# A two-layer graph network: the neighbour weights of its first layer are applied before or after the adjacency product

## The diff under test

The second pass no longer multiplies the adjacency with `x1 @ w_neigh_0.T`, but with `x1` itself, split under the constant scale 2^12. For each group the result is copied from PSUM to SBUF by ScalarE (`copy_neigh`), multiplied with the neighbour weights as one 512-column product into bank 0, and then summed as before. The load of the weights for the norm bound and the bound itself are gone. Chunk positions, the held blocks' schedule, PSUM banks and the order of the programs differ as shown.

```diff
-C_STATS, C_STD, C_NORM, C_TURN, C_COPY, C_SMALL, C_SPLIT, C_SELF, C_COPY_RT = 0, 1, 1, 2, 3, 4, 5, 6, 7
-HELD_CHUNKS = {1: {6: 1}, 2: {0: 1, 3: 1, 6: 2}, 3: {0: 2, 3: 1, 6: 1, 7: 1}, 4: {0: 2, 3: 1, 6: 1, 7: 1},
-               5: {0: 2, 3: 1, 6: 1, 7: 1}, 6: {0: 2, 3: 1, 6: 1, 7: 1}, 7: {0: 2, 3: 1, 6: 1}}
+C_STATS, C_STD, C_NORM, C_SPLIT, C_TURN, C_COPY, C_SELF, C_COPY_RT = 0, 1, 1, 2, 2, 3, 4, 5
+HELD_CHUNKS = {1: {4: 1, 6: 1}, 2: {1: 1, 4: 1, 5: 1, 7: 1}, 3: {0: 1, 2: 1, 4: 1, 5: 1, 7: 1},
+               4: {0: 1, 2: 1, 4: 1, 5: 1, 7: 1}, 5: {0: 1, 2: 1, 4: 1, 5: 1, 7: 1},
+               6: {0: 1, 2: 1, 4: 1, 5: 1, 7: 1}, 7: {0: 1, 2: 1, 4: 1, 5: 1, 7: 1}}
 LAST = GROUPS - 1
 SPLIT_EXP = 14
+X1_SCALE = 2.0 ** 12
...
-        MA, MB = 2, 1
+        MA, MB, MC = 2, 1, 0
         def acc_bank(g):
-            return 3 + g if g < HELD else (0, 3, 4)[g - HELD]
-        P3_BANKS = (5, 6, 7, 0)
+            return 3 + g if g < HELD else 3 + g - HELD
+        P3_BANKS = (6, 7, 3, 4)
         g1 = xparts[:].bitcast(F32)
         hidden_t = (turned[:], junk[:].bitcast(F32))
+        neigh_t = tuple(stage[:, SLOTS - 1, k * GW:(k + 1) * GW].bitcast(F32) for k in range(2))
...
-            act.wait_ge(wn0_in, 16)
-            nc.scalar.activation(turned[:, D:2 * D], turned[:, 0:D], ACT.Square, accum_out=peaks[:, 15:16]).then_inc(act_chain, 1)
-            act.wait_ge(act_chain, 1)
-            nc.scalar.activation(bound[:, 1:2], peaks[:, 15:16], ACT.Sqrt, scale=float(D)).then_inc(bound_ready, 1)
...
-            def split_g0(s):
-                act.wait_ge(g0_done, s + 1)
-                nc.scalar.activation(gparts[:, s * GT:(s + 1) * GT, 0:D], ps[:, MA, :].rearrange("p (t d) -> p t d", t=GT),
-                                     ACT.Copy, scale=scale[:, 1:2]).then_inc(g0_hi, 1)
+            def split_x1(s):
+                act.wait_ge(x1_ready, s + 1)
+                nc.scalar.activation(x1parts[:, s * GT:(s + 1) * GT, 0:D], rows[:, s * GT:(s + 1) * GT, :],
+                                     ACT.Copy, scale=X1_SCALE).then_inc(x1_hi, 1)
             def copy_rt(s):
                 act.wait_ge(rt_done, s + 1)
                 act.wait_ge(x1_stored, 16 * (s + 1))
+                act.wait_ge(x1_lo, s + 1)
...
+                        if c == C_SPLIT:
+                            split_x1(s - 1)
                         if c == C_COPY:
                             copy_x1t(s - 1)
-                        if c == C_SPLIT:
-                            split_g0(s - 1)
...
+            split_x1(GROUPS - 1)
             copy_x1t(GROUPS - 1)
-            split_g0(GROUPS - 1)
             copy_rt(GROUPS - 1)
+            def copy_neigh(g):
+                act.wait_ge(pass2_done, g + 1)
+                if g == 0:
+                    act.wait_ge(checked, NCHUNK)
+                    act.wait_ge(cast_dve, NCHUNK)
+                if g >= 2:
+                    act.wait_ge(nb_done, g - 1)
+                nc.scalar.activation(neigh_t[g % 2], ps[:, acc_bank(g), :], ACT.Copy).then_inc(neigh_ready, 1)
...
-            relu_h1(0)
-            for g in range(1, LAST):
+            copy_neigh(0)
+            copy_neigh(1)
+            for g in range(HELD):
                 relu_h1(g)
-                copy_g1(g - 1)
-            copy_g1(LAST - 1)
+                if g + 2 < HELD:
+                    copy_neigh(g + 2)
+                if g:
+                    copy_g1(g - 1)
+            copy_g1(HELD - 1)
+            for g in range(HELD, LAST):
+                copy_neigh(g)
+                relu_h1(g)
+                copy_g1(g)
             act.wait_ge(scale_ready, 2)
-            act.wait_ge(checked, NCHUNK)
-            act.wait_ge(cast_dve, NCHUNK)
             for g in range(LAST):
+                if g == HELD:
+                    copy_neigh(LAST)
                 split_g1(g, 2)
             relu_h1(LAST)
             copy_g1(LAST)
...
-            def neighbour_product0(s):
+            def neighbour_product0(g):
+                pe.wait_ge(neigh_ready, g + 1)
+                if g == 0:
+                    pe.wait_ge(pass1_read, GROUPS)
+                else:
+                    pe.wait_ge(h1_summed, g)
+                pe.matmul(ps[:, MC, :], wn0t_sb[:], neigh_t[g % 2], start=True, stop=True).then_inc(nb_done, 1)
+            def self_product0(s):
                 pe.wait_ge(x1t_ready, s + 1)
                 if s == 0:
                     pe.wait_ge(w_in, 16 * 3)
-                for t in range(GT):
-                    mm = pe.matmul(ps[:, MA, t * P:(t + 1) * P], turned[:, t * P:(t + 1) * P], wn0t_sb[:],
-                                   start=True, stop=True)
-                mm.then_inc(g0_done, 1)
-            def self_product0(s):
-                pe.wait_ge(g0_lo, s + 1)
                 pe.matmul(ps[:, MA, :], ws0t_sb[:], turned[:], start=True, stop=True).then_inc(rt_done, 1)
             def pass2_block(g, jg):
-                pe.wait_ge(g0_lo, jg + 1)
+                pe.wait_ge(x1_lo, jg + 1)
                 first = held_first[g] == (g, jg) if g < HELD else jg == 0
                 last = held_last[g] == (g, jg) if g < HELD else jg == GROUPS - 1
                 for j in range(jg * GT, (jg + 1) * GT):
                     for part in range(2):
-                        mm = pe.matmul(ps[:, acc_bank(g), :], gparts[:, j, part * D:(part + 1) * D], a8[:, g, j, :],
+                        mm = pe.matmul(ps[:, acc_bank(g), :], x1parts[:, j, part * D:(part + 1) * D], a8[:, g, j, :],
...
-            pe.wait_ge(bound_ready, 1)
-            turn_peaks((0, 1), 1)
-            spread_peaks(2, 1)
+            turn_peaks((0,), 1)
+            spread_peaks(1, 1)
             for s in range(GROUPS):
                 for c in range(CHUNKS):
                     pass1_chunk(s, c)
                     if s and c == C_TURN:
                         turn_x1(s - 1)
-                    if s and c == C_SMALL:
-                        neighbour_product0(s - 1)
                     if s and c == C_SELF:
                         self_product0(s - 1)
             ready = [b for b in held_rest if b[1] < GROUPS - 1]
-            third = -(-len(ready) // 3)
-            for b in ready[:third]:
-                pass2_block(*b)
+            half = -(-len(ready) // 2)
             turn_x1(GROUPS - 1)
-            for b in ready[third:2 * third]:
-                pass2_block(*b)
-            neighbour_product0(GROUPS - 1)
-            for b in ready[2 * third:]:
+            for b in ready[:half]:
                 pass2_block(*b)
             self_product0(GROUPS - 1)
-            for g in range(GROUPS):
-                if g < HELD:
-                    pass2_block(g, GROUPS - 1)
-                    if g >= 2:
-                        small_products1(g - 2)
-                    continue
-                if g == HELD:
-                    pe.wait_ge(pass1_read, GROUPS)
-                else:
-                    pe.wait_ge(h1_summed, g - HELD)
+            for b in ready[half:]:
+                pass2_block(*b)
+            for g in range(HELD):
+                pass2_block(g, GROUPS - 1)
+                if g >= 1:
+                    neighbour_product0(g - 1)
+                if g >= 2:
+                    small_products1(g - 2)
+            for g in range(HELD, GROUPS):
+                pe.wait_ge(neigh_ready, g - HELD + 1)
                 for jg in range(GROUPS):
                     pass2_block(g, jg)
-                    if g == HELD and jg == 0:
+                    if jg == 0:
+                        neighbour_product0(g - 1)
+                    if g == HELD and jg == 1:
                         small_products1(g - 2)
-                    if jg == (2 if g == HELD else 0):
+                    if jg == 2:
                         small_products1(g - 1)
-                    if g == LAST and jg == 3:
+                    if g == LAST and jg == 4:
                         pe.wait_ge(g1_copied, LAST)
                         turn_peaks((2, 4), 3)
...
-                    if g == LAST and jg == 4:
+                    if g == LAST and jg == 5:
                         pe.wait_ge(u_copied, LAST)
                         spread_peaks(1, 2)
             most, rest = range(0, LAST * GT), range(LAST * GT, TILES)
-            pe.wait_ge(h1_summed, LAST)
+            pe.wait_ge(neigh_ready, LAST)
             pass3_part(0, most, 0)
+            neighbour_product0(LAST)
+            pass3_part(1, most, 0)
             small_products1(LAST)
-            pass3_part(1, most, 0)
+            pass3_part(2, most, 0)
             pe.wait_ge(g1_copied, GROUPS)
             turn_peaks((3,), 4)
-            pass3_part(2, most, 0)
+            pass3_part(3, most, 0)
             pe.wait_ge(u_copied, GROUPS)
             spread_peaks(1, 3)
-            pass3_part(3, most, 0)
             for t in range(4):
                 pass3_part(t, rest, 1).then_inc(pass3_done, 1)
             for t in range(4, TILES):
...
-            def split_g0_lo(s):
```

(44 more changed lines are left out.)

## The computation

```python
x1 = layernorm(x + (x + A @ x))
h  = relu(x1 @ w_self_0.T + (A @ x1) @ w_neigh_0.T)
u  = relu(h @ w_self_1.T + (A @ h) @ w_neigh_1.T)
out = layernorm(x1 + u)
```

## The kernel as it stood

| what | value |
|---|---|
| time, median of 3 runs (range) | 418.33 us (417.19 to 418.47) |
| profiled execution, span | 417.4 us |
| TensorE products busy | 378.7 us (91%) |
| VectorE busy | 256.8 us (62%) |
| ScalarE busy | 142.9 us (34%) |
| TensorE idle before its first product (the norm bound of the weights, L299, released it) | 12.4 us |
| TensorE idle before first-pass products (L447), all | 18.2 us |
| from 60 to 100 us: TensorE busy, DMA | 35.08 us, 312 GB/s |
| from 100 to 140 us: TensorE busy, DMA | 39.24 us, 356 GB/s |
| from 140 to 180 us: TensorE busy, DMA | 40.00 us, 336 GB/s |
| from 215 to 235 us: TensorE busy | 19.93 us |
| from 235 to 300 us: TensorE busy | 64.38 us |
| from 300 to 410 us: TensorE busy | 109.70 us |

### Profiler output for the unedited kernel

How to read it: one execution, slowest core, us unless ns; L and a number is a source line. 1 busy time by engine, 2 the same in 40 slices (tenths; PEclk the granted TensorE clock), 3 DMA queues, 4 the chain that set the end, 5 groups by cost and what they waited for, 6 DMA issues and landing times.

```text
span 417.4 us, 7310 instructions
## 1 busy us (share of the span) xinstructions
PE 378.7 (91%) x2816; PEld 281.4 (67%) x2816; DVE 256.8 (62%) x794; ACT 142.9 (34%) x165; POOL 0.9 (0%) x8
## 2 busy tenths in 40 slices
PE   0295888798999999999999999999999999999993
PEld 0174666566768576776865575544778888888882
DVE  3777769449576676857762350112639987777775
ACT  1856456445555645556441230111401110000000
POOL 0000000000000000000000000000000000000000
PEclk9999899989999999999999999999999999999998
DMA  9999899987989979898830000000312001000000
GB/s 246 361 357 350 320 386 342 330 306 237 403 315 359 416 256 398 318 368 363 307 122 25 2 1 2 0 0 2 100 40 64 27 25 28 27 5 23 27 28 27
DMA packets 23538, 76.30 MB, mean 183 GB/s; under 512 B 1488, under 2 KB 14288, under 8 KB 15312
## 3 DMA queue, kind: packets, MB, share of 16 engines
q1 hardware_dynamic: 19280, 73.73, 48.1%
q10 hardware_dynamic: 4224, 2.10, 1.7%
HBM read 71.63 MB, written 4.19 MB: 182 GB/s over the span
## 4 chain that ended last, share of the span: by engine, by line
PE 66%; DMA 17%; DVE 12%; issue 2%; ACT 2%; SPq 1%; DVEq 0%
PE ps L557 27%; PE ps L483 20%; DMA stage<-in_adj_t 16%; PE ps L447 12%; DVE junk L636 5%; PE ps L500 4%; DMA turned<-in_wn 1%; PE ps L474 1%; DVE rows L677 1%; SPq L227 1%; PE ps L467 1%; DVE stats L653 1%; ACT a L305 1%; DVE a L642 1%; DVE rows L649 1%
## 5 line engine op out<-in xcount | busy, mean ns | idle before, releaser
L447 PE MATMUL ps<-xparts,a 128*128 128x256 f16 x1024 | 124.1, 280 | 18.2 <-ACT a L305 9.5
L447 PEld LDWEIGHTS ps<-xparts,a 128*128 128x128 fp8e4 x1024 | 101.7, 100 | 41.8 <-ACT a L305 13.7
L483 PE MATMUL ps<-a,gparts 128*128 128x512 fp8e4 x512 | 117.2, 381 | 0.0
L305 ACT ACTIVATE a<-stage 128x1536 fp8e4<-128x1536 int32 x64 | 94.7, 1481 | 61.9 <-DMA stage<-in_adj_t 61.8
L557 PE MATMUL ps<-stage,a 128*128 128x256 f16 x1024 | 112.6, 273 | 0.3 <-DVE rows L790 0.3
L557 PEld LDWEIGHTS ps<-stage,a 128*128 128x128 fp8e4 x1024 | 99.9, 98 | 12.6 <-DVE rows L790 0.6
L483 PEld LDWEIGHTS ps<-a,gparts 128*128 128x128 f16 x512 | 50.1, 98 | 56.3 <-issue 4.2
L636 DVE CUSTOM_DVE_ANT_0 junk<-stage 128x1024 bf16<-128x1024 uint32 x64 | 78.0, 1219 | 0.0
L790 DVE SCALAR_TENSOR_TENSOR rows<-ps,inv,rows 128x128 f32<-128x128 f32 x128 | 44.6, 349 | 18.1 <-PE ps L557 18.0
L642 DVE CAST a<-stage 128x512 fp8e4<-128x512 int32 x64 | 27.0, 422 | 42.0 <-DMA stage<-in_adj_t 41.6
L402 ACT ACTIVATE std<-mv,cols 128x1 f32<-128x1 f32 x32 | 9.4, 295 | 95.3 <-DVE mv L803 95.3
(11 more groups left out here) (61 smaller groups left out, 195.3 us busy)
## 6 DMA issues: line engine op xcount, KB each, us to landing
stage<-in_adj_t SPq DMA_DIRECT2D x64, 1024.0 KB, 7.0
rows<-in_x SPq DMA_DIRECT2D x4, 512.0 KB, 5.8
x_dram<-rows ACTq DMA_DIRECT2D x8, 256.0 KB, 11.8
out<-rows SPq DMA_DIRECT2D x7, 256.0 KB, 2.3
out<-rows SPq DMA_DIRECT2D x4, 64.0 KB, 1.5
w1t_sb<-in_w_t SPq DMA_DIRECT2D x1, 128.0 KB, 9.8
turned<-in_wn SPq DMA_DIRECT2D x1, 64.0 KB, 5.7
wn0t_sb<-in_wn_t SPq DMA_DIRECT2D x1, 64.0 KB, 10.1
```

Source lines behind the costliest of these rows:

```text
L305: nc.scalar.activation(a8[:, g, c * GT:c * GT + ACT_TILES, :], stage[:, n % SLOTS, 0:ACT_TILES * GW].rearrange("p (t i) -> p t i", t=ACT_T ...
L447: mm = pe.matmul(sums1[:, t, :], a8[:, s, j, t * P:(t + 1) * P], xparts[:, j, :], start=(j == 0 and t % 2 == 0), stop=(j == TILES - 1), sk ...
L483: mm = pe.matmul(ps[:, acc_bank(g), :], gparts[:, j, part * D:(part + 1) * D], a8[:, g, j, :], start=(first and j == jg * GT and part == 0 ...
```

## Timing with the edit

Slower: a run takes 8.6% more time than it did.

| | before | changed |
|---|---|---|
| time, median (range), 4 runs each | 417.76 us (416.94 to 418.47) | 455.14 us (449.74 to 461.86) |
| ratio, 95% interval | 1 | 1.0864 (1.0807 to 1.0921) |

The kernel became 37 us slower, where 9 us were forecast, and the time lies far outside the range of 422 to 431 us. The profiled execution of the changed kernel took 461.86 us (span 460.1 us), the longest of its four and 6.7 us over their median, and the ratios here leave out executions like it that are more than 1.5% above the fastest of their kernel.

A forecast was written before the change was run, and what follows sets the result against it. It took TensorE to bound the kernel most of the time, so added idle counts. Terms: 418.3 - 0.8 + 5.1 + 1.0 + 0.6 + 2.4 + 1.0 = 427.6 us; it predicted 427.3 us, 422 to 431.

The forecast's parts named there:

- the one on the first pass: First pass: the adjacency stream runs at 336 GB/s of at most some 356, so lighter groups soon wait for data, +1 us.
- Its stream figure: First pass: the adjacency stream, running at 336 GB/s, can reach at most some 356 GB/s.
- the seven neighbour products that leave the first pass: First pass, in the case for about 416 us: seven moved products make it 6.2 us shorter; chance of faster 0.07.
- the wide neighbour products: Behind each second-pass group: eight wide weight products take about 8.3 us, against 8.4 us before, so the work is the same.
- The idle ahead of the last turning: After the last first-pass product: rows are turned before the held blocks run, so VectorE's normalising is no longer filled, +5.1 us.
- The wait for the last scale's split: After the last scale is spread: products needing its split follow at once, no longer under a third-pass part, +2.4 us.
- the waits for the layer-product bank: Held groups: ScalarE copies the next neighbour sum before the layer product whose bank is awaited, twice about 0.5 us, +1.0.
- the 0.6 us for the last splits: Third pass: one block fewer lies between it and the scale, so its first tile waits for the last splits, +0.6.
- The start: Kernel start: the wait for the weight norm and one small product go, -0.8 us.

## Afterwards

### Why the prediction was right in direction and wrong in size

The prediction said 427.3 us (422 to 431) and slower (its terms add up to 427.6 us); the change gave 455.14 us against 417.76 us before.

**The main cause was not in the sum.** The change moved ScalarE's copy of the self product from chunk 7 to chunk 5 of a group. That copy overwrites the normalised rows and waits until they are stored, and the store, issued at chunk 3 as before, took 10 to 13.5 us to land beside the adjacency stream. Before, the copy came four chunks (12 us) behind the issue and waited 1.9 us in the whole kernel; now it came two chunks behind and waited 40.5 us. ScalarE also casts the chunks, so casts, loads and TensorE stopped: against the kernel with the copy alone put back, TensorE's idle time ahead of first-pass products was 43.0 us instead of 15.6 us. With the copy alone put back at chunk 7 the changed kernel took 424.86 us; with the copy left at chunk 5, its wait gone and the store issued behind it (which stores other values) it took 428.63 us. So 27 to 30 of the 37 us come from this wait, with what it did to the clock.

The page of the profile of the kernel before had the warning: its row for the store says 11.8 us from issue to landing. In the diff the copy's number goes from 7 to 5 and the store's stays at 3, so the distance fell from 12.4 to 6.2 us, from just above the landing to half of it.

```profile
x_dram<-rows ACTq DMA_DIRECT2D x8, 256.0 KB, 11.8
```

**The step that failed** is the one on the first pass: it treated that pass as a balance of TensorE's work and the stream's rate ("lighter groups there soon wait for data: +1 us"). It put ScalarE's waits at the new chunk positions at nothing, without a reason; the wait for the store alone was 40.5 us. Its stream figure was not a ceiling either: with the copy back at chunk 7 the stream moved 360 GB/s from 100 to 200 us, where the prediction had at most some 356. The prediction also gave the seven neighbour products that leave the first pass as 6.2 us; seven of eight groups' share of 8.4 us is 7.4 us. With that, its terms put the first pass's end some 3.6 us earlier than the 216.5 us before, at about 213 us. Without the wait, it ended at 208.75 us with the copy back at chunk 7, at 212.85 us with the two gaps behind the first pass filled as well (the first pass has the same program), and at 212.60 us with the wait taken out: the terms were right to within what executions differ by, and the wait, with an end at 246.23 us in the changed kernel, was what they lacked.

**Idle time costs more than its length** was missing as well. The changed kernel's TensorE got 0.50 of its clock (1.2 GHz) after a hole of 4.0 us and kept the full clock after one of 2.2 us. Its profiled execution, the longest of its four, took 38.1 us more than that of the kernel with the copy at chunk 7 (the medians are 30.3 us apart): 27.4 us were idle time ahead of first-pass products, and 10.5 us were the same products running longer. The Trainium skill, "TensorE: Matmul & The Clock Gate", section "HAM oscillation — how this bites in real kernels", describes a kernel in which each wait for data puts the array back to the half rate. This trace agrees for the longer hole, with 3.6 us for the 16 products behind the 4.0 us, against 1.9 us behind the 2.2 us.

**The steps that held.** Work kept its size: the wide neighbour products take 8.2 us, where 8.3 were expected. The idle ahead of the last turning was forecast at 5.1 us and measured at 5.2 us, and a stretch at the half clock behind it (with the copy back at chunk 7, 6.72 us for 24 products instead of 5.34) came on top. The wait for the last scale's split was forecast at 2.4 us and measured at 2.4 us. With three held blocks ahead of the turning and the scale spread within a third-pass tile, the kernel with the copy at chunk 7 came down by 7.8 us to 417.09 us, the time before. The two smaller terms came out smaller, and no run isolates them: the waits for the layer-product bank were to grow by 1.0 us and went from 0.6 to 0.7 us, and the 0.6 us for the last splits show as 0.16 us. The start was forecast at -0.8 us; TensorE's first product waited 11.4 us instead of 12.4 us.

So the sum described the kernel without the moved copy well: 427.6 us by its terms, 424.86 us measured. That is not all accuracy: the half clock behind the turning (1.4 us) was missing, the two small terms were 1.3 us too large together, and the first pass of that profiled execution ended 4 us earlier than the terms have it.

**What stays open.** The same distance of two chunks between store and copy costs much less when both stand later in the group: 8 us in the changed kernel (store at chunk 5, copy at 7), and 3.8 us in the kernel before, where 20.1 us of wait were mostly absorbed. The store lands sooner there (medians of 9.2 and 7.7 us against 11.2 us), which makes the wait shorter; why it does, and why so little of the rest reached TensorE, no run separates.

### What to carry to other kernels

When a diff shifts positions in a software pipeline, check for each moved wait the distance from its producer in time, and for DMAs take the measured time to landing under load, not the transfer's size. A wait on an engine that also feeds the stream can stop the stream, so look at what else stands in that engine's program behind it. And where idle time of TensorE is long enough to lower the granted clock, count the slower products behind it besides the idle time itself.

### What the runs showed of the hardware

In the changed kernel the seven stores of 256 KB issued beside loads of 1 MiB from another engine took 9.6 to 13.5 us to land (median 11.4 us); the eighth, issued at 252.59 us behind the last load, took 3.4 us. Issued two chunks later in a group, seven such stores took 6.8 to 12.6 us in the changed kernel and 5.8 to 12.8 us in the kernel before. The Trainium skill, "DMA: Bandwidth & Descriptors", section "Issuing engines are not separate DMA queues", says that transfers issued from different engines run on the same 16 DMA engines and interleave; the landing times of the changed kernel fit that: its stores (issued by ScalarE) took 9.6 us or more beside the loads (issued by SyncE) and 3.4 us without them.

The granted clock stayed at 1.00 after 2.2 us idle and was 0.50 behind the holes of 4.0 us (mid-pass) and of 5.2 us (ahead of the last turning).
